# A graph layer, short LSTMs and a routed expert layer: the experts' rows laid out experts innermost, a new place for bias and mask, whole fp32 products for the second expert weight, and a new order

**Profile.** How to read it: one execution, slowest core, us unless ns; L and a number is a source line. 1 busy time by engine, 2 the same in 40 slices (tenths; PEclk the granted TensorE clock), 3 DMA queues, 4 the chain that set the end, 5 groups by cost and what they waited for, 6 DMA issues and landing times.

```text
span 90.5 us, 1758 instructions; the slowest of 8 cores (89.1 to 90.5 us)
## 1 busy us (share of the span) xinstructions
PE 83.3 (92%) x576; PEld 73.9 (82%) x576; DVE 62.4 (69%) x172; ACT 51.3 (57%) x125; POOL 35.4 (39%) x77
## 2 busy tenths in 40 slices
PE   4999999869949999889999999999999999999970
PEld 1358998668928888769999998999999989999960
DVE  1057635279975798995898895759998698484640
ACT  0514361499999996847785474547673622415410
POOL 7019990199997879057430006630000002000000
PEclk9999999999999999999999999999999999999999
DMA  0798998800000000000000000000001001000201
GB/s 0 186 340 184 325 304 300 295 33 0 0 4 7 0 0 0 0 0 7 0 0 0 0 0 0 7 0 0 0 0 58 0 11 58 0 0 0 65 0 58
DMA packets 2715, 5.07 MB, mean 56 GB/s; under 512 B 433, under 2 KB 1170, under 8 KB 2578
## 3 DMA queue, kind: packets, MB, share of 16 engines
q1 hardware_dynamic: 2416, 4.56, 16.5%
q10 hardware_dynamic: 290, 0.39, 1.5%
HBM read 4.43 MB, written 0.52 MB: 55 GB/s over the span
## 4 chain that ended last, share of the span: by engine, by line
PE 70%; DMA 14%; ACT 4%; SPq 3%; DVE 3%; issue 2%; DVEq 0%
DMA ew_raw<-in_expert_w 14%; PE bank L525 7%; PE bank L526 7%; PE bank L527 7%; PE bank L636 6%; PE bank L781 4%; PE bank L782 4%; PE bank L785 4%; PE bank L647 4%; PE bank L763 4%; PE bank L681 3%; PE bank L682 3%; PE bank L686 3%; PE bank L692 2%; PE bank L577 2%
## 5 line engine op out<-in xcount | busy, mean ns | idle before, releaser
L881 ACT ACTIVATE gact<-bank,gbias 128x256 f32<-128x256 f32 (+1 forms) x52 | 21.4, 493 | 10.8 <-PE bank L686 7.8
L901 ACT ACTIVATE hm_hi<-bank 128x512 fp32r<-128x512 f32 x16 | 9.2, 595 | 6.2 <-PE bank L527 5.5
L928 DVE SCALAR_TENSOR_TENSOR hm_lo<-bank,hm_hi 128x512 fp32r<-128x512 f32 x16 | 10.7, 685 | 1.6 <-ACT hm_hi L901 1.5
L449 POOL TENSOR_TENSOR x2T<-h_of_p,xT 128x64 f32<-128x64 f32 (+6 forms) x18 | 7.0, 413 | 12.2 <-DVE h_of_p L1029 12.2
L421 POOL TENSOR_TENSOR ve<-mv,eps 128x2 f32<-128x2 f32 x8 | 1.8, 227 | 20.6 <-DVE mv L937 20.6
L781 PE MATMUL bank<-hm_hi,ew_hi 128*128 128x256 f32 x32 | 8.9, 302 | 0.0
L525 PE MATMUL bank<-xn2T_hi,ew_hi 128*128 128x256 f32 x24 | 8.8, 365 | 0.0
L782 PE MATMUL bank<-hm_hi,ew_lo 128*128 128x256 f32 x32 | 8.2, 279 | 0.0
L887 ACT ACTIVATE tc<-cell 128x256 f32<-128x256 f32 (+1 forms) x15 | 6.4, 434 | 2.8 <-DVE cell L1003 2.1
L429 POOL TENSOR_TENSOR lw_lo<-lw_raw,lw_hi 128x256 fp32r<-128x256 f32 x10 | 7.9, 802 | 0.0
L636 PE MATMUL bank<-h_of_p,lw_whole 128*128 128x256 f32 x28 | 6.8, 382 | 1.2 <-DVE h_of_p L1029 1.2
(11 more groups left out here) (140 smaller groups left out, 240.1 us busy)
## 6 DMA issues: line engine op xcount, KB each, us to landing
lw_raw<-in_lstm_w SPq DMA_DIRECT2D x5, 256.0 KB, 11.5
ew_raw<-in_expert_w SPq DMA_DIRECT2D x1, 1040.0 KB, 12.8
x_nat<-in_x_nat SPq DMA_DIRECT2D x2, 256.0 KB, 4.8
lw_whole<-in_lstm_w SPq DMA_DIRECT2D x2, 256.0 KB, 7.4
xT<-in_xT SPq DMA_DIRECT2D x1, 512.0 KB, 9.3
out_x<-x_nat SPq DMA_DIRECT2D x4, 128.0 KB, 1.9
adj<-in_adjT ACTq DMA_DIRECT2D x1, 256.0 KB, 6.1
gw<-in_gnn_w ACTq DMA_DIRECT2D x1, 128.0 KB, 4.9
```

The lines of the kernel that those rows point to most:

```text
L881: nc.scalar.activation(gact[:, BUFFER[k], q, 0:N], gate_ps(k, i, q), ACT.Tanh if q == G_ else ACT.Sigmoid, bias=gbias[:, b:b + 1]).then_in ...
L901: nc.scalar.activation(hm_hi[i % NHM][:, :], mid_bank(k, j)[:, :], ACT.Relu).then_inc(hm_hi_ready, 1)
L928: return nc.vector.scalar_tensor_tensor(out=dst, in0=src, scalar=0.0, in1=hi.bitcast(F32), op0=ALU.max, op1=ALU.subtract)
```

**Old kernel.**

| | before |
|---|---|
| time, median of 3 runs | 92.02 us (91.63 to 92.52) |
| profiled execution, span of the slowest core | 90.5 us |
| TensorE matmul busy | 83.3 us, 92% |
| VectorE busy | 62.4 us, 69% |
| ScalarE busy | 51.3 us, 57% |
| GpSimd busy | 35.4 us, 39% |
| granted TensorE clock | full, in all 40 slices |
| chain that ended last | TensorE 70%, DMA 14%, ScalarE 4%, VectorE 3% |

**Computes.**

```python
x = x + gnn_lstm(layernorm(x))        # x: (32, 256, 128)
# gnn: h = relu(adj @ (h @ Wg + bg)), twice; then, for p = 1..4, an LSTM over
# windows of p tokens, whose last state replaces the window's last token
def ffn(x):                           # on layernorm(x); E = 32 experts, H = 32, D = 128
    xf = x.reshape(-1, D)
    idx = argmax(xf @ router_w.T + router_b, axis=-1)
    h = relu(einsum('nd,ndh->nh', xf, W1[idx]) + b1[idx])
    return relu(einsum('nh,nhd->nd', h, W2[idx]) + b2[idx])
x = x + ffn(layernorm(x))
```

**Change tried.** The inner rows of the experts are laid out with the experts innermost: a tile of 128 rows holds four inner units of all 32 experts, so a row's expert is its partition modulo 32, in every tile. The bias is then one value a partition, and ScalarE adds it in its relu, which becomes two instructions of 256 columns (one a tile) in place of one of 512. The bf16 bias products, their table and its mask are gone. VectorE multiplies the relu's output with the one-hot (a row for each of 4 x 32 partitions) where before it took the lo part. The second weight is used as loaded, one fp32 product a tile in place of three fp32r products. The first weight is split through strided views; the second is loaded last, by 32 transfers of four partitions each, where it had been part of one transfer of all the expert weights. The expert weight's products no longer wait for the one-hot; the masks do. All four lists are in a new order.

```diff
 ORDER = {
     "PE":
-        "warm10 t0 gb wc t2 t1 u0 t3 u1 u2 y0 y1 y2 z0 u3 z2 z1 a0 a1 y3 X00 z3 X10 a2 a3 X20 X30 X40 X50 Et0 X41  "
-        "H41 Ex0 X51 El0 H51 Eo0 Ew00 Ew01 Eb00 Eb01 X60 Et1 Eb02 X61 H61 Eb03 Ex1 X62 El1 H62 Eq00 Eo1 Eq01 Eq02  "
-        "Eb10 X63 Eb11 X64 Et2 H64 Eb12 Eq03 X65 Ex2 H65 Eb13 El2 X66 H66 Eq10 Eo2 Eq11 Eq12 Eb20 Et3 Eq13 Eb21 Eq20  "
-        "Eb22 Ex3 Eq21 Eb23 El3 Ew31 Eq22 Ew30 Eo3 Eq23 Eb30 Eb31 Eb32 Eq30 Eb33 Eq31 Eq32 Eq33",
+        "warm10 t1 t0 wc gb t2 u0 t3 u2 u1 y0 y2 z0 y1 a0 u3 z1 z2 X00 a1 y3 a2 z3 X10 a3 X20 X30 X40 X50 Et0 X41 H41  "
+        "Ex0 X51 El0 H51 Ew00 Ew01 Ew02 Eo0 X60 Ew03 Et1 X61 H61 Ex1 Eq00 X62 El1 H62 Eq01 Ew10 Eo1 Eq02 Eq03 Ew11  "
+        "X63 Ew12 Et2 X64 H64 Ex2 Eq10 X65 El2 H65 Ew13 Ew20 X66 H66 Eq11 Eq12 Ew21 Eo2 Ew22 Et3 Eq13 Ew23 Eq20 Ex3  "
+        "Eq21 Ew30 El3 Eq22 Eq23 Ew31 Eo3 Ew32 Ew33 Eq30 Eq31 Eq32 Eq33",
     "ACT":
-        "load table t0 wc gb t1 t2 y0 t3 lw0 adj y1 y2 a0 ew0 ew1 a1 y3 ew2 G00 G10 a2 T00 T10 a3 lw1 G20 G30 T20  "
-        "T30 lw2 G40 hb0 T40 G50 eb hb1 T50 G41 Ex0 hb2 T41 hb3 lw3 G51 Eo0 T51 lw4 Em00 G60 T60 Em01 Em02 ew3 G61  "
-        "Ex1 T61 Em03 G62 Eo1 T62 Em10 G63 T63 G64 T64 Em11 Em12 Ex2 G65 Em13 T65 G66 Eo2 T66 Em20 Em21 Ex3 Em22  "
-        "Em23 Eo3 Em30 Em31 Em32 Em33",
+        "load table t1 t0 wc t2 gb y0 t3 lw0 adj y1 y2 a0 G00 a1 ew0 y3 lw1 lw2 a2 T00 G10 a3 T10 G20 G30 T20 T30 eb  "
+        "G40 T40 hb0 hb1 ew1 lw3 G50 hb2 G41 Ex0 T50 T41 G51 Er00 T51 hb3 Er01 Eo0 Er02 G60 T60 Er03 G61 Ex1 T61 lw4  "
+        "G62 T62 Eo1 Er10 Er11 G63 T63 Er12 G64 Ex2 T64 G65 Er13 T65 Er20 G66 T66 Eo2 Er21 Er22 Er23 Ex3 Er30 Eo3  "
+        "Er31 Er32 Er33",
...
+        b1 = sb("b1", [P, EQ])
...
         lw_whole = sb("lw_whole", [P, 2, 4 * P])
-        ew_hi, ew_lo = hi_lo("ew", [P, 2 * E * HE])
+        ew_hi, ew_lo = hi_lo("ew", [P, E * HE])
...
-        hm_hi, hm_lo = ([t[:, n, :] for n in range(NHM)] for t in hi_lo("hm", [P, NHM, QP * BLOCK]))
+        hm = [t[:, 2 * n:2 * n + 2, :].rearrange("p b t -> p (b t)") for t in (x_t, u_s) for n in range(2)]
...
+        def in_tiles(w, n, half, count):
+
+            c = slice(n * PIECE + half * 2 * P, n * PIECE + half * 2 * P + count * 2 * P)
+            return w[:, c].rearrange("p (j r e) -> p j r e", r=HE // EQ, e=E) if n < 2 else w[:, c]
+
+        def raw_tiles(n, half, count):
+
+            if n >= 2:
+                return in_tiles(ew_raw, n, half, count)
+            at = n * EQ // 2 + half * 2
+            return ew_raw[:, W1_AT:W1_AT + E * HE].rearrange("p (e r j) -> p j r e", r=HE // EQ, j=EQ)[:, at:at + 2 * count]
 
...
-            sp.dma_start(ew_raw[:, :], expert_w_d).then_inc(ew_loaded, 16)
-            sp.dma_start(eb_raw[:, :], expert_b_d).then_inc(eb_loaded, 16)
+            sp.dma_start(ew_raw[:, W1_AT:W1_AT + E * HE], expert_w_d[:, 0:E * HE]).then_inc(w1_loaded, 16)
+            sp.dma_start(ew_raw[:, R_AT:R_AT + E], expert_w_d[:, 2 * E * HE:2 * E * HE + E]).then_inc(w1_loaded, 16)
+            sp.dma_start(eb_raw[:, :], expert_b_d[:, HE:HE + P + E]).then_inc(eb_loaded, 16)
+            sp.dma_start(b1[:, :], expert_b_d[0:E, 0:HE].rearrange("e (r j) -> r e j", j=EQ)).then_inc(b1_loaded, 16)
             for p in (3, 4):
                 load_weight(sp, f"ih{p}").then_inc(lw_loaded[p - 1], 16)
                 load_weight(sp, f"hh{p}").then_inc(lw_loaded[p - 1], 16)
+            w2_v = expert_w_d[:, E * HE:2 * E * HE].rearrange("(i r j) (t d) -> r t i j d", i=P // HE, j=EQ, d=P)
+            for r in range(HE // EQ):
+                for t in range(EQ):
+                    sp.dma_start(ew_raw[r * E + t * P // HE:r * E + (t + 1) * P // HE, W2_AT:W2_AT + E * HE], w2_v[r, t]).then_inc(w2_loaded, 16)
 
             for k in range(NBLOCK):
...
-
...
-                    pe.wait_ge(hm_lo_ready, i - 1)
+                    pe.wait_ge(mid_read, i - 1)
...
-                    if not ahead:
-                        pe.wait_ge(ew_lo_made, (j * QP * P + QP * P - 1) // (2 * P) + 1)
-                        mid_is_free(k, i)
-                    for n in range(QP):
-                        o = mid_bank(k, j)[:, n * BLOCK:n * BLOCK + BLOCK]
-                        e = slice((j * QP + n) * EPT, (j * QP + n) * EPT + EPT)
-                        w = slice(W1_AT + (j * QP + n) * P, W1_AT + (j * QP + n) * P + P)
-                        mm = nc.tensor.matmul(o, b1_sel[:, e, :].rearrange("p e h -> p (e h)"), ohT[:, cols(k)],
-                                              start=not ahead, stop=ahead, skip_group_check=ahead)
-                        if not ahead:
-                            mm = three(o, ew_hi[:, w], ew_lo[:, w], xn2T_hi[:, cols(k)], xn2T_lo[:, cols(k)], False, True)
+                        mm = nc.tensor.matmul(out[n], ew_hi[:, w[n]], xn2T_lo[:, cols(k)], start=False, stop=True, skip_group_check=True)
                     mm.then_inc(mid_ready, 1)
                 else:
...
-                    c = [slice(n * BLOCK, n * BLOCK + BLOCK) for n in range(QP)]
-                    w = [slice(W2_AT + (j * QP + n) * P, W2_AT + (j * QP + n) * P + P) for n in range(QP)]
-                    pe.wait_ge(ew_lo_made, (w[-1].stop - 1) // (2 * P) + 1)
+                        pe.wait_ge(ohT_ready, k + 1)
+                        nc.tensor.matmul(o, eb_cat[:, 0:P], ohT[0:3 * E, cols(k)], start=True, stop=False)
+                    pe.wait_ge(w2_loaded, 16 * 32)
+                    pe.wait_ge(hm_masked, i + 1)
                     for n in range(QP):
-                        nc.tensor.matmul(o, ew_hi[:, w[n]], hm_hi[i % NHM][:, c[n]], start=False, stop=False)
-                        nc.tensor.matmul(o, ew_lo[:, w[n]], hm_hi[i % NHM][:, c[n]], start=False, stop=False)
-                    pe.wait_ge(hm_lo_ready, i + 1)
-                    for n in range(QP):
-                        mm = nc.tensor.matmul(o, ew_hi[:, w[n]], hm_lo[i % NHM][:, c[n]], start=False, stop=j * QP + n == EQ - 1)
+                        at = W2_AT + (j * QP + n) * P
+                        mm = nc.tensor.matmul(o, ew_raw[:, at:at + P], hm[i % NHM][:, n * BLOCK:n * BLOCK + BLOCK], start=False,
+                                              stop=j * QP + n == EQ - 1)
                     mm.then_inc(hm_used, 1)
...
+                    act.wait_ge(*((w1_loaded, 32) if n < 2 else (w2_loaded, 16 * 32)))
                     if n == 0:
                         hi_of(router[:, 0, :], ew_raw[:, R_AT:R_AT + E])
-                    hi_of(ew_hi[:, c], ew_raw[:, c]).then_inc(ew_hi_made, 1)
+                    hi_of(in_tiles(ew_hi, n, 0, 2), raw_tiles(n, 0, 2)).then_inc(ew_hi_made, 1)
 
             def gnn(kind, b):
...
-                else:
-                    i = k * EQ // QP + j
+                elif kind == "r":
+
+                    i = k * NUNIT + j
+                    act.wait_ge(b1_loaded, 16)
                     act.wait_ge(mid_ready, i + 1)
                     if i >= NHM:
                         act.wait_ge(hm_used, i - NHM + 1)
-                    nc.scalar.activation(hm_hi[i % NHM][:, :], mid_bank(k, j)[:, :], ACT.Relu).then_inc(hm_hi_ready, 1)
+                    for n in range(QP):
+                        c, at = slice(n * BLOCK, n * BLOCK + BLOCK), j * QP + n
+                        last = nc.scalar.activation(hm[i % NHM][:, c], mid_bank(k, j)[:, c], ACT.Relu, bias=b1[:, at:at + 1])
...
-                    dve.wait_ge(hm_hi_ready, i + 1)
-                    relu_lo_of(hm_lo[i % NHM][:, :], mid_bank(k, j)[:, :], hm_hi[i % NHM][:, :]).then_inc(hm_lo_ready, 1)
+                elif kind == "k":
+
+                    i = k * NUNIT + j
+                    dve.wait_ge(mid_read, i + 1)
+                    dve.wait_ge(ohT_ready, k + 1)
+                    by_tile = hm[i % NHM].rearrange("p (n t) -> p n t", n=QP)
+                    picked = ohT[:, cols(k)].unsqueeze(1).to_broadcast([P, QP, BLOCK])
+                    nc.vector.tensor_tensor(by_tile, by_tile, picked, ALU.mult).then_inc(hm_masked, 1)
                 else:
...
```

More of the change, by code:

```diff
@@ L45 @@
 QUAD = 32
-UNPICKED = -1e30
 I_, F_, G_, O_ = 0, 1, 2, 3
@@ L122 @@
 QP = 2
-W1_AHEAD = [(0, 0), (0, 1), (NBLOCK - 1, 0), (NBLOCK - 1, 1)]
+NUNIT = 4
 def final_after(t):
@@ L159 @@
     "PE":
[4 rows of a table removed]
[4 rows of a table added]
     "ACT":
[4 rows of a table removed]
[4 rows of a table added]
     "DVE":
[5 rows of a table removed]
[5 rows of a table added]
     "Pool":
-        "const0 lp0 lp1 const1 lp2 gbias lp3 mask lw0a lw0b ew0a ew0b ew1a ew1b ew2a ew2b e10 lw1a lw1b e20 e11 e12  "
-        "e13 lw2a lw2b p0 hb0 hb1 e21 hb2 e22 hb3 e23 e30 e31 lw3a lw3b p1 ew3a lw4a e4 ew3b lw4b p2 p3",
+        "const0 lp0 lp2 lp1 lw0a const1 lw0b lp3 gbias ew0a lw1a lw1b e10 e20 e21 ew0b lw2a e11 e12 e13 p0 e22 e23  "
+        "lw2b ew1a lw3a hb0 ew1b lw3b hb1 hb2 hb3 e30 e31 p1 lw4a e4 lw4b p2 p3",
 }
@@ L182, in gnn_lstm_moe @@
     EQ = E * HE // P
-    EPT = P // HE
     TILES = TOK // P
```

(74 more changed lines are left out.)

**After the run.** New time over old: 1.029, so slower.

The changed kernel takes 94.56 us (median of 4 runs, 94.23 to 94.97) against 91.82 us before: ratio 1.029, 95% interval 1.024 to 1.035. Forecast were 85.2 us and a faster kernel.

The account below looks back on a forecast made before the run. TensorE was taken to bound the kernel from 45 to 88 us; 92.0 less 5.3 (of 8 us saved on TensorE) less 1.5 (at the start) gave 85.2 us, 8 times in 10 between 83.0 and 87.8 us.

Parts of the forecast that it names:

- the 8 us forecast as saved on TensorE: From 45 to 88 us: 4.2 us from the removed bias products and 3.7 us from the second weight's fp32 products.
- The bound: From 45 to 88 us TensorE bounds the kernel, busy for 42.74 of 43 us; VectorE has 33.14, ScalarE 21.27.
- two thirds of it: Of the 8 us saved on TensorE, 5.3 us reach the end, as VectorE is nearly full and chains run in sequence.
- its two terms: TensorE's savings from 45 to 88 us: bias products removed, 4.2 us, and second weight as whole fp32 products, 3.7 us.
- The price of a whole fp32 product: Second weight on TensorE: about 0.22 us a product, a unit 0.45 instead of 0.68 us, sixteen units saving 3.7 us.
- The bias products: On TensorE, a bias product costs about 0.13 us a tile, 32 times, so removing them saves 4.2 us.
- The step that VectorE's work stays the same: From 45 to 88 us the mask replaces a lo part of the same 512 columns, so VectorE keeps its 33 us.
- ScalarE's 3 us more: From 45 to 88 us a second relu instruction a unit adds about 3 us, which ScalarE has room for.
- its strongest rival: Second-weight units wait for relu, one-hot and mask; 8 us of waiting, ending at 93.5 us; slower by over 1%: 0.03.
- 1.5 us for ScalarE's gates: At the start, gates first and the first weight loaded alone remove most of ScalarE's 1.69 us wait, giving 1.5 us.

Follow-up runs that it names:

- both lists moved: The changed kernel with stretches of VectorE's and GpSimd's lists, and some first-weight units on TensorE, put back near the order of before: 96.94 us.

**Why the prediction was wrong.**

**The main cause.** The changed kernel takes 94.56 us against 91.82 because the new order starts the first gates of the seven-step LSTM stream 3.4 us late (41.8 against 38.4 us), and nothing of the change's own saving is left to pay for it. With the change in full and only the lists up to the stream's second step put back, those gates start at 38.5 us and the kernel took 92.67 us, 0.5% above the kernel before (interval 0.0 to 1.0%). The early half of the new lists, with its late start, is 1.9 us of the 2.7 (2.2 by the ratios, 1.029 and 1.005, to the kernel before as timed beside each). For the rest, and in place of the 8 us forecast as saved on TensorE, the change saves no time on TensorE's path: what the removed bias products give, the fp32 products take, and the mask adds a wait. That wait is why the early lists alone aren't the whole answer: with the change in full and all four lists in the order of before, the gates start at 38.6 us and the kernel still took 94.62 us, since there the mask holds TensorE up behind the last gates. The late half of the new lists takes most of that back (94.62 to 92.67 us), and the early half loses as much at the start.

**The bound.** The prediction said that TensorE bounds the kernel from 45 to 88 us, since it is busy for 42.74 of 43 us. That holds only in part. Matmuls overlap: a row of the trace lasts 0.28 us and the next starts 0.12 us later, so pauses of up to about 0.16 us (0.28 less 0.12) don't show as idle, and a busy share near 100% doesn't say that each us of work counts. Between the first and last gates, a step waits for the state of the step before. After the change VectorE had made a step's state at 71.39 us (0.42 us from 70.97), TensorE's other products had been issued by 71.11, and the step's product followed at 71.54:

```profile
70.97 0.42 DVE L1011 TENSOR_TENSOR hs_hi<-gact,tc 128x256 fp32r<-128x256 f32 x1 [0.59 <-ACT tc L871]
```

```profile
71.11 0.28 PE L531 MATMUL bank<-hb_lo,lw_hi 128*128 128x256 f32 x1
71.54 0.36 PE L685 MATMUL bank<-hs_hi,lw_hi 128*128 128x256 f32 x1
```

With three fp32r passes in place of whole fp32 products, in the changed kernel with the lists of before, that stretch took 29.6 us and not 29.7, and all of the gain of 1.0 us came behind the last gates. The prediction did say that not all comes through, and took two thirds of it, but of a sum that had the wrong sign in one of its two terms.

**The price of a whole fp32 product: the step that failed first.** The prediction divided eight rows that end in 1.89 us by eight and called 0.22 us a product. A product is two rows. The page of before had it, with 28 rows for the 14 products that the code makes for the two-token LSTM (3, 4, 3 and 4 gates):

```profile
L636 PE MATMUL bank<-h_of_p,lw_whole 128*128 128x256 f32 x28 | 6.8, 382 | 1.2 <-DVE h_of_p L1029 1.2
```

So a product of 256 columns takes 0.43 us, a unit of two 0.86, and each of 16 units costs 0.18 us more than six fp32r products (0.68 us), 3 us in all, where 3.7 us less had been forecast. With that part alone put into the kernel before, the median core's span rose from 89.8 to 92.1 us, and the time to 96.15 us. The step that failed is the price itself, and with it the sum of 8 us: by these distances TensorE's work falls by 1.2 us (4.2 less 3), and its busy time fell from 83.3 to 82.7. What the price is worth depends on what stands beside it: in the changed kernel, three passes in its place gave 0.6 us with the new lists and 1.0 us with those of before. The Trainium skill, on the page "FP8 and Floating Point Precision", section "TensorE Precision Notes", says that a true fp32 product takes four passes through the array. The trace agrees: an fp32r product of 256 columns takes 0.11 to 0.12 us from start to start, a whole fp32 product 0.43, which is nearly four of them, so three fp32r products are the cheaper way here.

**The bias products.** That a bias product costs 0.13 us a tile, 4.2 us in all, stands as a reading of TensorE. Its worth was less: with the fp32 products in both, the kernel with bias products took 50.5 us from the first gates to TensorE's end (30.2 us to the last gates and 20.3 behind them), and the one with the bias in the relu, in the order of before and with the mask off the path, 48.2 (29.7 and 18.5), so 2.3 us. The two kernels differ in the rest of the change too (ScalarE's relu in two, the order of a few units), so the figure is that of the new place of the bias as a whole. It is what the fp32 products had taken, and the second kernel ran in 92.4 us, the time of the kernel before (ratio 1.000).

**The mask.** The step that VectorE's work stays the same was right for the single instruction (0.68 to 0.69 us for the mask and for the lo part, but 1.22 for one mask of 16); VectorE's busy time rose by 2 us all the same (62.4 to 64.4), about 1.7 us of it in that mask and in the three cell products spoken of below. ScalarE's 3 us more was right (51.3 to 54.7 us busy). What the sum left out is where the mask stands. The lo part ran beside the hi products, which waited for the relu alone; the mask stands between relu and every product. The prediction named this as its strongest rival, at 8 us, and gave it no part of the sum. In the changed kernel with the lists of before it costs 2.2 us: with the products waiting for the relu alone and the mask written to a buffer that nothing reads, so that each engine does the same work, the time fell from 94.62 to 92.4 us. The new order hides it: 17.2 us from the last gates to the end, against 20.6. It runs first-weight units further ahead, which is the likely reason; no run changed that alone.

**The new order at the start.** The prediction gave 1.5 us for ScalarE's gates, freed from the wait for the whole expert weight. The stream's first gates came 3.4 us later instead. ScalarE's wait of 1.69 us did go, and the first gates are evaluated at 15.8 and not 19.2 us. But nothing of it arrives: the second batch of whole-fp32 gate products starts at 27.2 us, against 27.0 before (slowest cores). From there on the new lists lose. Splits of weights on ScalarE and GpSimd now stand ahead of and beside the LSTM's steps, and VectorE's cell products took 0.92, 0.94 and 0.62 us for 0.49, 0.42 and 0.42. With GpSimd's splits moved behind its other work (and two first-weight units of TensorE behind the step after), but VectorE's list left, they took 0.60, 0.74 and 0.62 us and the first gates started at 40.1 us, so 1.7 of the 3.4 us are this; how the other half divides among ScalarE's, VectorE's and TensorE's lists wasn't taken apart. The Trainium skill, page "SBUF — State Buffer", section "Who interferes with whom", states that a VectorE instruction with two SBUF inputs contends with a GpSimd instruction that reads SBUF. The trace agrees: with both lists moved, the same three instructions took 0.42 us each while GpSimd was idle.

**What stays open.** In the kernel before, the slowest core of a run is about 0.6 us above the median core, after the change 0.5 to 1.7, and with the change in the lists of before about 1.2. The granted clock (below) is a part of it in the changed kernel; with the lists of before no core's clock fell, and the rest is unexplained. Of the 2.2 us that the mask costs there, 0.9 stand in the trace as idle time of TensorE; that the rest hides in pauses which the overlap covers is likely and not shown.

**What to carry to other kernels.**

Price a product by the distance between starts and divide the rows by the number of calls in the code; an fp32 product is two rows and costs nearly four fp32r ones here. A step that puts work between relu and product, where work ran beside the products before, can cost as much in waits as it takes off TensorE (here 2.2 us against 2.3), and a busy share near 100% of overlapping matmuls doesn't prove that TensorE sets the time. When a change comes with a new order, time the order on its own and in parts: here its late half was worth 1.9 us (94.62 to 92.67) and its early half cost 1.9 us (92.67 to 94.56).

**What the runs showed of the hardware.**

The granted clock fell on some cores where TensorE had paused, and not on others with the same pause. In the changed kernel 6 of 32 core executions have a mean granted clock of 0.98; with the lists of before none of 32, and in the kernel before, timed beside the last runs, none of 152. With the second weight as whole fp32 products alone it is 2 of 32; on the one that the profile holds, the clock fell between 15 and 25 us (0.91 and 0.75 in its two halves), where TensorE was busy for 3.25 us of the first 5. One such core of the changed kernel, and then another at the full clock (each line is the stretch from 40 to 45 us, with its length, the busy time of TensorE, its weight loads, VectorE, ScalarE and GpSimd, and then the granted clock, the DMA share and GB/s):

```profile
40.00:45.00 5.00, 3.78 (x16) 3.81 (x17) 3.80 (x6) 3.65 (x11) 3.02 (x5) 0.66 0.02 3
```

```profile
40.00:45.00 5.00, 3.45 (x25) 2.96 (x24) 4.18 (x9) 3.78 (x10) 2.99 (x5) 1.00 0.01 3
```

On the slower core TensorE had stood idle for 1.54 us ahead of the first gates. The other seven cores of that execution had stood idle there for 1.53 to 1.56 us and kept the full clock; why one falls and the others don't, no run shows. On the slower core then:

```profile
41.22 0.39 PE L670 MATMUL bank<-hb_hi,lw_hi 128*128 128x340 f32 x1 [1.54 <-DVE hb_hi L1011]
41.45 0.37 PE L671 MATMUL bank<-hb_hi,lw_lo 128*128 128x340 f32 x1
41.62 0.49 PE L670 MATMUL bank<-hb_hi,lw_hi 128*128 128x340 f32 x1
41.90 0.49 PE L671 MATMUL bank<-hb_hi,lw_lo 128*128 128x340 f32 x1
42.18 0.49 PE L670 MATMUL bank<-hb_hi,lw_hi 128*128 128x340 f32 x1
```

Products of 340 columns start 0.28 us apart in place of 0.15: the lower level, 1.2 GHz, until about 45 us. Such cores end 1.1 us later than the others (92.5 against 91.4 us, medians), and in each of the four runs one of them has the longest span (once a core at the full clock has the same). Since the slowest core is the time, a fall of the clock on one core in five was paid in at least three of these four runs.
